# Decoder layer on one core: normed result turned amid the next pair's scores, queries turned behind the probabilities, and the work around pair 0's maximum put in another order

## The chip, the cores and the metric
One NeuronCore of a Trainium2 chip. The metric is device time in microseconds (us): the median of 3 runs before the change is 1457.38 us (1456.34 to 1457.99). Engines: PE (TensorE, matrix products), DVE (VectorE), ACT (ScalarE), POOL (GpSimd, which also issues DMAs), SP (SyncE, which issues DMAs).

## What is computed
One decoder layer over 16 sequences of 56 tokens, width 512, all in float32:

```python
x = _layernorm(x + mixer(x))            # state-space mixer: in-projection, conv, decay, out-projection
x = _layernorm(x + softmax(x @ ctx.T) @ ctx)   # ctx: 1500 keys of width 512 per sequence
x = _layernorm(x + x @ W_base.T + b + lora(x)) # 8 experts of rank 16, top 2 by a softmax router
```

The mixer takes the first 1190 us or so. The change touches what follows it: attention over 1500 keys, and the routed feed forward.

## The kernel before, in words
After the mixer the work goes by **pairs**: two sequences of 56 tokens lie in one 128-row tile, so there are 8 pairs, u = 0 to 7. The result of the mixer lies in `acc`, 7 tiles of 128 tokens. DVE sums a tile (`last_sum(t)`) and takes its statistics (`norm1_stats(t)`), POOL makes scale and shift (`ln1_scale(t)`), ACT applies them (`first_norm(t)`), and POOL's DMAs lay the tokens of a pair into `x1p` (`load_x1(u)`, three buffers, 2 or more DMAs each).

For each pair:

- PE turns `x1p` (`turn_queries`, L1345: four 128x128 transposes into PSUM bank `turn`), ACT copies it into `qT` by 16 copies (`queries`, L742).
- DVE turns the keys into `keysT` (`keys_part(u, r, half)`, L990): six parts of two transposes for a pair, r = 0 to 2 for the three loaded units of its context, half = 0 or 1 for the two halves of the width. Each transpose adds 1 to semaphore `kT_set`, 12 for a pair.
- PE makes the scores (`score`, L1454): 16 blocks, each of 8 matmuls on 32x64 parts of the array. The first 8 blocks read half 0 of the keys, the last 8 half 1. Pair 0 has its own `score_first`.
- DVE takes the maximum (`score_max`, L1085), ACT the exponential with its sum (`probs_exp`, L774).
- PE turns the probabilities (`turn_probs`, L1525, 12 transposes). DVE evacuates the first third (L1090), ACT the other two (L780). PE multiplies them with the context (`values`, L1539, 48 matmuls).
- DVE adds `x1p` to the result (`norm2_sum`, L1099) and normalises it (`norm2_stats`, POOL's `rstd2` L511, `norm2_apply` L1110) to `x2`.
- PE turns `x2` (`turn_x2`, L1499, four transposes into bank `misc`), ACT evacuates it (`x2_evac`, L768) to `x2T`, and PE makes routing and base products (`feed_forward`, L1507 and L1511). DVE routes (L1116 to L1140), PE turns the weighted low-rank rows (L1515) and adds them (`lora`, L1519), DVE normalises a third time (POOL's `rstd3` L515, L1162), and the rows are stored (`store`, L497).

Every engine does its work strictly in the order in which the program lists it, and waits at semaphores. That order is written out by hand, one loop over u for each engine. Of pair u on PE: the scores of u, `turn_x2(u - 1)`, `turn_queries(u + 1)`, `feed_forward(u - 1)`, `turn_probs(u)`, `values(u)`. The feed forward of a pair thus stands within the next pair's turn. On POOL the second norm's `rstd2(u - 1)` comes first in a turn, then `load_x1(u + 2)`. SP loads context units in order into a ring of 6 units of 2 MB; the weights of the feed forward go out on the same queue (L370), ahead of unit 6, once all seven tile sums are done.

Of the kernel before, what the change touches and what calls it, by code (L numbers as in the profile page):

```python
# [25 lines left out]
PAIRS = SEQS // 2  # L26
# [30 lines left out]
def layer_kernel(nc, A):  # L57
    ctx = ExitStack()
    with ctx:
# [323 lines left out]
        def _(pool):  # L383
# [121 lines left out]
            ln1_scale(2)  # L505
            ln1_scale(3)
            load_x1(2)
# [17 lines left out]
            for u in range(PAIRS + 1):  # L525
                if u >= 1:
                    rstd2(u - 1)
                if 1 <= u < PAIRS - 2:
                    load_x1(u + 2)
# [5 lines left out]
                if u + 4 < TT:  # L535
                    ln1_scale(u + 4)
# [7 lines left out]
        def _(act):  # L544
# [190 lines left out]
            def queries(u, blocks):  # L735
# [4 lines left out]
                for c in blocks:  # L740
                    for row in range(4):
                        last = a(qT[SQ * row:SQ * (row + 1), :, c, :], src[SQ * c:SQ * (c + 1)], ACT.Copy)  # L742
                if 3 in blocks:
                    last.then_inc(s["q_set"], 1)
# [40 lines left out]
            for t in range(1, 4):  # L785
                first_norm(t)
            for u in range(PAIRS):
# [5 lines left out]
                if 1 <= u < PAIRS - 1:  # L793
                    queries(u + 1, (0, 1))
                probs_evac(u, 1)
                probs_evac(u, 2)
                if u == 0:
                    queries(1, range(4))
                elif u + 1 < PAIRS:
                    queries(u + 1, (2, 3))  # L800
                if u + 4 < TT:
                    first_norm(u + 4)
# [8 lines left out]
        def _(dve):  # L811
# [257 lines left out]
            for t in range(1, TT):  # L1069
                last_sum(t)  # L1070
                if t < 4:
                    norm1_stats(t)
# [92 lines left out]
            for u in range(PAIRS + 1):  # L1165
# [12 lines left out]
                if following:  # L1178
                    keys_part(u + 1, 0, 0)
# [4 lines left out]
                if following:  # L1184
                    keys_part(u + 1, 0, 1)
                if u < PAIRS:
                    probs_evac(u)
                if u >= 1:
                    route(u - 1)
                if following:  # L1190
                    keys_part(u + 1, 1, 0)
# [3 lines left out]
                if following:  # L1195
                    keys_part(u + 1, 2, 0)
                    keys_part(u + 1, 2, 1)
                if u + 4 < TT:
                    norm1_stats(u + 4)
# [8 lines left out]
        def _(pe):  # L1208
# [270 lines left out]
            def score(u):  # L1479
                pe.wait_ge(s["q_set"], u + 1)  # L1480
                pe.wait_ge(s["exps_done"], u)
                pe.wait_ge(s["pT_evac0"], u)
                pe.wait_ge(s["pT_evac12"], 2 * u)
                for b in range(NB):
                    if b == 0:
                        pe.wait_ge(s["kT_set"], 12 * u + 10)
                    elif b == NB // 2:
                        pe.wait_ge(s["kT_set"], 12 * u + 12)
# [142 lines left out]
```

## Time and profile before

| | |
|---|---|
| median of 3 runs | 1457.38 us (1456.34 to 1457.99) |
| profiled execution | 1460.17 us, span 1458.4 us |
| PE busy | 1418.3 us, 97% of the span |
| DVE busy | 986.8 us, 68% |
| ACT busy | 758.7 us, 52% |
| POOL busy | 505.0 us, 35% |
| mean granted TensorE clock | 0.991 |

The span is the time from the first to the last instruction in the profile. The profiled execution is one more run of the same program with the profiler on. An engine's order of time gives start, length, engine, source line, operation, output and input tiles, and how often it is repeated without a break; in square brackets stands how long the engine was idle before it and what ended that idle time. Granted clock 1.00 is 2.4 GHz, 0.50 is 1.2 GHz. A matmul's recorded length is longer than the step from one matmul to the next, since they overlap; costs are therefore taken from start to start.

### The profile page before, as it was taken

How to read it: one execution, taken by the hardware profiler on the slowest of the kernel's cores; microseconds unless marked ns; L12 is line 12 of the kernel's file. 1: busy time of each engine (PE TensorE's matmuls, PEld its weight loads, DVE VectorE, ACT ScalarE, POOL GpSimd, SP SyncE). 2: the span in 40 equal slices, each digit the busy share in tenths (PEclk: the TensorE clock that was granted, in tenths of full speed). 3: DMA queues.
4: the chain of work that ended last, by engine and by line, in shares of the span. 5: the costliest groups of instructions: out<-in, count | busy, mean ns of one | idle time of the engine just before them, and what ended most of it. 6: DMA issues, size and time to landing. Idle time of an engine off the chain costs nothing.

```text
span 1458.4 us, 29669 instructions
## 1 busy us (share of the span) xinstructions
PE 1418.3 (97%) x12560; PEld 1160.6 (80%) x12560; DVE 986.8 (68%) x1304; ACT 758.7 (52%) x1022; POOL 505.0 (35%) x374
## 2 busy tenths in 40 slices
PE   6999999999999999999999999999999998999996
PEld 5888989898989888988898889888888854545452
DVE  5784768476847684768476747674767496888764
ACT  6775637563746274637463646364636345543340
POOL 5252425242534153415342534243424221112101
PEclk9999999999999999999999999999999998999998
DMA  5431213121312131213121322131212177566600
GB/s 166 124 106 51 86 44 99 59 86 40 100 55 87 41 99 59 82 41 99 59 83 40 100 59 87 44 99 63 74 52 70 73 277 263 191 256 266 189 29 13
DMA packets 53405, 142.57 MB, mean 98 GB/s; under 512 B 9781, under 2 KB 9909, under 8 KB 47011
## 3 DMA queue, kind: packets, MB, share of 16 engines
q1 hardware_dynamic: 51604, 137.13, 28.9%
q0 software_dynamic: 1600, 3.44, 0.7%
q8 instruction: 99, 1.62, 0.5%
q14 instruction: 32, 0.26, 0.1%
q10 hardware_dynamic: 70, 0.11, 0.0%
HBM read 136.53 MB, written 2.29 MB: 95 GB/s over the span
## 4 chain that ended last, share of the span: by engine, by line
PE 89%; DVE 6%; ACT 2%; issue 1%; POOL 1%; DMA 0%; SPq 0%; DVEq 0%; POOLq 0%; ACTq 0%
PE bank L1231 45%; PE bank L1298 20%; PE bank L1539 6%; PE bank L1454 5%; PE bank L1275 4%; PE bank L1262 4%; PE bank L1511 2%; DVE conv L863 1%; PE bank L1525 1%; DVE keysT L990 1%; PE bank L1507 1%; DVE decay L922 1%; PE bank L1285 1%; PE bank L1519 1%; PE bank L1499 0%
## 5 line engine op out<-in xcount | busy, mean ns | idle before, releaser
L1231 PE MATMUL bank<-h_hi,w_hi 128*128 128x448 f32 x1152 | 337.6, 374 | 2.7 <-DVE conv L863 2.1
L437 POOL TENSOR_TENSOR y_lo<-yg,y_hi 128x896 fp32r<-128x896 f32 x63 | 134.2, 2130 | 582.4 <-ACT y_hi L621 542.4
L1231 PE MATMUL bank<-h_lo,w_hi 128*128 128x448 f32 x1152 | 327.4, 365 | 0.0
L1231 PE MATMUL bank<-h_hi,w_lo 128*128 128x448 f32 x1152 | 326.9, 365 | 0.0
L863 DVE SCALAR_TENSOR_TENSOR conv<-bank,conv_w,conv 128x880 f32<-128x880 f32 (+2 forms) x240 | 268.0, 1117 | 84.9 <-ACT conv L594 79.1
L1231 PEld LDWEIGHTS bank<-h_hi,w_lo 128*128 128x128 f32 x1152 | 216.4, 188 | 17.4
L1231 PEld LDWEIGHTS bank<-h_lo,w_hi 128*128 128x128 f32 x1152 | 216.4, 188 | 17.1
L420 POOL TENSOR_TENSOR w_lo<-w_raw,w_hi 128x512 fp32r<-128x512 f32 x144 | 186.9, 1299 | 109.5 <-ACT w_hi L561 108.1
L1231 PEld LDWEIGHTS bank<-h_hi,w_hi 128*128 128x128 f32 x1152 | 207.9, 188 | 20.7 <-DVE conv L863 2.6
L910 DVE TENSOR_TENSOR hd_dt<-bank,dt_j 128x512 f32<-128x512 f32 x128 | 82.4, 685 | 203.3 <-PE bank L1262 203.0
L1298 PE MATMUL bank<-wo_hi,y_hi 128*128 128x512 f32 x420 | 165.3, 394 | 0.0
L621 ACT ACTIVATE y_hi<-yg 128x896 fp32r<-128x896 f32 x64 | 60.9, 951 | 200.5 <-DVE yg L890 200.2
L1298 PE MATMUL bank<-wo_lo,y_hi 128*128 128x512 f32 x420 | 163.7, 390 | 0.0
L1298 PE MATMUL bank<-wo_hi,y_lo 128*128 128x512 f32 x420 | 163.4, 389 | 0.0
L601 ACT ACTIVATE hid<-conv 128x896 f32<-128x896 f32 x64 | 61.0, 953 | 147.6 <-DVE conv L863 147.3
L444 POOL TENSOR_TENSOR sqsum<-sq,sqsum 128x896 f32<-128x896 f32 x54 | 115.1, 2131 | 0.0
L594 ACT ACTIVATE conv<-bank,conv_b,conv_w 128x896 f32<-128x896 f32 x80 | 87.1, 1088 | 30.3 <-PE bank L1231 30.2
L1298 PEld LDWEIGHTS bank<-wo_hi,y_hi 128*128 128x128 f32 x420 | 78.8, 188 | 19.3 <-issue 2.7
L1454 PE MATMUL bank<-keysT,qT 32*64 32x384 f32 (+1 forms) x2048 | 89.7, 486 | 3.0 <-issue 2.4
L1298 PEld LDWEIGHTS bank<-wo_hi,y_lo 128*128 128x128 f32 x420 | 78.8, 188 | 16.7
L1298 PEld LDWEIGHTS bank<-wo_lo,y_hi 128*128 128x128 f32 x420 | 78.9, 188 | 15.8
L561 ACT ACTIVATE w_hi<-w_raw 128x512 fp32r<-128x512 f32 x144 | 88.0, 617 | 0.0
(182 smaller groups left out, 1906.4 us busy)
## 6 DMA issues: line engine op xcount, KB each, us to landing
w_raw<-in_w_in SPq DMA_DIRECT2D x144, 256.0 KB, 2.9
decay<-cs_scratch SPq DMA_DIRECT2D x128, 196.0 KB
ring_a<-in_context SPq DMA_DIRECT2D x24, 1024.0 KB, 7.2
ring_b<-in_context SPq DMA_DIRECT2D x21, 1024.0 KB
wo_raw<-in_w_out SPq DMA_DIRECT2D x64, 256.0 KB, 2.7
ring_b<-in_context SPq DMA_DIRECT2D x3, 896.0 KB
acc<-in_x SPq DMA_DIRECT2D x1, 1792.0 KB, 8.9
out<-z POOLq DMA_DIRECT2D x14, 112.0 KB, 3.9
```

What stands on the lines that cost most here:

```text
L420: g_.tensor_tensor(w_lo[:, slot, :], w_raw[:, slot, :], w_hi[:, slot, :].bitcast(f32), ALU.subtract).then_inc(s["w_low"], 1)
L437: g_.tensor_tensor(y_lo[:, c % 4, :], yg[:, c % 2, :], y_hi[:, c % 4, :].bitcast(f32), ALU.subtract).then_inc(s["y_low"], 1)
L444: g_.tensor_tensor(out=sqsum[:], in0=sq[:], in1=sqsum[:], op=ALU.add).then_inc(s["sqsum_done"], 1)
L561: a(w_hi[:, idx % 3, :], w_raw[:, idx % 3, :], ACT.Copy).then_inc(s["w_high"], 1)
L594: a(seqs(conv[:, m % 2, :]), bank_seqs(proj[idx % 2]), ACT.Identity, bias=conv_b[:, bass.ds(col, 1)], scale=conv_w[:, bass.ds(col, 1), TAP ...
L601: a(real(dst), seqs(conv[:, m % 2, :]), ACT.Silu).then_inc(s["silu_done"], 1)
L863: v.scalar_tensor_tensor(out=dst[:, :, sh:LEN], in0=src[:, :, 0:LEN - sh], scalar=conv_w[:, bass.ds(col, 1), TAPS - 1 - sh], in1=dst[:, :, ...
L910: v.tensor_tensor(hd_dt[:, 4 * r:4 * r + 4, :].rearrange("p q (h d) -> p q h d", h=2), yt[:, r, :].rearrange("p (q h d) -> p q h d", q=4, ...
L1231: last = mm(place, w[:, k * P:(k + 1) * P], x[:, k, half * HALF:(half + 1) * HALF], start=(k == 0 and i == 0), stop=(k == KT - 1 and i == 2))
L1298: last = mm(ob[:, b, :], y[:, c, tok], w[:, c, :], start=(c == 0 and i == 0), stop=(c == 3 and i == 2))
L1454: last = mm(scores[PAD * q:PAD * (q + 1), row, :].rearrange("p (j i) -> p j i", i=SQ)[:, :, 0:n], qT[lo:lo + SQ, b // 4, b % 4, PAD * q:PA ...
L1539: last = mm(pv[PAD * q:PAD * (q + 1), :], probsT[0:KP, KB * r + j, PAD * q:PAD * (q + 1)], piece(KR * u + r)[0:KP, q, j * DM:(j + 1) * DM] ...
```

## The change
On PE, `turn_x2(u - 1)` moves from behind the 16 score blocks of pair u to between blocks 11 and 12, and `turn_queries(u + 1)` from ahead of `feed_forward` to behind `turn_probs`. On ACT the 16 copies of `queries` are no longer split around the evacuation of the probabilities; all 16 stand behind it. On DVE, in pair 0, the maximum comes ahead of the sums of tiles 4 to 6, of the statistics of tiles 2 and 3 and of pair 1's first keys; pair 1's keys are turned by halves (all of half 0, then all of half 1), and its scores ask for 6 of the 12 transposes at first, where the other pairs ask for 10. The statistics, scale, norm and `load_x1` of the later tiles and pairs move back: tile u + 2 in turn u, where it was tile u + 4, and `load_x1(u + 2)` stands at the end of POOL's turn, behind `ln1_scale(u + 2)`, where it stood behind `rstd2`.

```diff
 # POOL
             load_x1(0)
             ln1_scale(1)
             load_x1(1)
-            ln1_scale(2)
-            ln1_scale(3)
-            load_x1(2)
...
             for u in range(PAIRS + 1):
                 if u >= 1:
                     rstd2(u - 1)
-                if 1 <= u < PAIRS - 2:
-                    load_x1(u + 2)
                 if u >= 2:
                     rstd3(u - 2)
                     store(u - 2)
                 if u >= 1:
                     add_bias(u - 1)
-                if u + 4 < TT:
-                    ln1_scale(u + 4)
+                if u + 2 < TT:
+                    ln1_scale(u + 2)
+                if u < PAIRS - 2:
+                    load_x1(u + 2)
 # ACT
             first_norm(0)
             first_queries()
-            for t in range(1, 4):
-                first_norm(t)
+            first_norm(1)
             for u in range(PAIRS):
...
-                if 1 <= u < PAIRS - 1:
-                    queries(u + 1, (0, 1))
                 probs_evac(u, 1)
                 probs_evac(u, 2)
-                if u == 0:
-                    queries(1, range(4))
-                elif u + 1 < PAIRS:
-                    queries(u + 1, (2, 3))
-                if u + 4 < TT:
-                    first_norm(u + 4)
+                if u + 1 < PAIRS:
+                    queries(u + 1)
+                if u + 2 < TT:
+                    first_norm(u + 2)
 # DVE
-            for t in range(1, TT):
-                last_sum(t)
-                if t < 4:
-                    norm1_stats(t)
+            last_sum(1)
+            norm1_stats(1)
+            last_sum(2)
+            last_sum(3)
...
-                if following:
+                if following and u >= 1:
                     keys_part(u + 1, 0, 0)
                 if u < PAIRS:
                     score_max(u)
                 if u >= 1:
                     route_logits(u - 1)
                 if following:
-                    keys_part(u + 1, 0, 1)
+                    keys_part(u + 1, 0, 1 if u >= 1 else 0)
                 if u < PAIRS:
                     probs_evac(u)
                 if u >= 1:
                     route(u - 1)
+                if u == 0:
+                    keys_part(1, 1, 0)
+                    keys_part(1, 2, 0)
+                    for t in range(4, TT):
+                        last_sum(t)
                 if following:
-                    keys_part(u + 1, 1, 0)
+                    if u == 0:
+                        keys_part(1, 0, 1)
+                    else:
+                        keys_part(u + 1, 1, 0)
                     keys_part(u + 1, 1, 1)
                 if u >= 1:
                     hw_evac(u - 1)
                 if following:
-                    keys_part(u + 1, 2, 0)
+                    if u >= 1:
+                        keys_part(u + 1, 2, 0)
                     keys_part(u + 1, 2, 1)
-                if u + 4 < TT:
-                    norm1_stats(u + 4)
+                if u == 0:
+                    norm1_stats(2)
+                if 0 < u <= TT - 3:
+                    norm1_stats(u + 2)
                 if u < PAIRS:
                     norm2_sum(u)
 # PE
             def score(u):
...
                     if b == 0:
-                        pe.wait_ge(s["kT_set"], 12 * u + 10)
+                        pe.wait_ge(s["kT_set"], 12 * u + (6 if u == 1 else 10))
                     elif b == NB // 2:
                         pe.wait_ge(s["kT_set"], 12 * u + 12)
+                    if b == 12:
+                        turn_x2(u - 1)
                     last = score_block(b)
...
                 else:
                     score(u)
                 if u >= 1:
-                    turn_x2(u - 1)
-                if u >= 1:
-                    if u + 1 < PAIRS:
-                        turn_queries(u + 1)
                     feed_forward(u - 1)
                 for r in range(KR):
                     turn_probs(u, r)
-                if u == 0:
-                    turn_queries(1)
+                if u + 1 < PAIRS:
+                    turn_queries(u + 1)
                 values(u, 0)
```

## Rows read from the trace of the kernel before

**Rows 1.** The page: PE's busy time and share; the score matmuls.

```profile
PE 1418.3 (97%) x12560; PEld 1160.6 (80%) x12560; DVE 986.8 (68%) x1304; ACT 758.7 (52%) x1022; POOL 505.0 (35%) x374
...
L1454 PE MATMUL bank<-keysT,qT 32*64 32x384 f32 (+1 forms) x2048 | 89.7, 486 | 3.0 <-issue 2.4
```

**Rows 2.** Order of time on PE, pair 0 to pair 1's scores.

```profile
1207.52 2.82 PE L1525 MATMUL bank<-ident,probs 128*128 128x128 f32 x12 [6.64 <-ACT probs L774]
1210.13 1.06 PE L1345 MATMUL bank<-ident,x1p 128*128 128x128 f32 x4
...
1222.51 10.63 PE L1454 MATMUL bank<-keysT,qT 32*64 32x384 f32 x256
```

**Rows 3.** Order of time on DVE, pair 0.

```profile
1199.81 2.07 DVE L979 SCALAR_TENSOR_TENSOR acc<-part,rg,acc 128x512 f32<-128x512 f32 x3
1201.79 2.36 DVE L990 STREAM_TRANSPOSE keysT<-ring_b 128x1024 f32<-128x1024 f32 x2
1204.08 1.72 DVE L1085 TENSOR_REDUCE smalls<-bank 128x1 f32<-128x1536 f32 x1
...
1208.67 0.69 DVE L1090 COPY probs<-bank 128x512 f32<-128x512 f32 x1 [0.60 <-PE bank L1525]
1209.28 9.12 DVE L990 STREAM_TRANSPOSE keysT<-ring_b 128x1024 f32<-128x1024 f32 x8
```

**Rows 4.** Order of time on ACT, pair 0.

```profile
1205.83 1.54 ACT L774 ACTIVATE probs<-bank,smalls 128x1536 f32<-128x1536 f32 x1
...
1211.23 9.59 ACT L742 ACTIVATE qT<-bank 32x512 f32<-32x512 f32 x16 [0.26 <-PE bank L1345]
```

**Rows 5.** Tile x1p on POOL, DMAs of pair 1: ns min/median/max.

```profile
L490 POOL DMA_DIRECT2D x1p<-acc x3: 518/538/570, 1200.4 to 1201.5; - x3
...
DMA to landing us min/median/max: 5.5/5.7/7.1
```

**Rows 6.** Stretches: length, busy PE, PEld, DVE, ACT, POOL; clock, DMA, GB/s.

```profile
1202.80:1213.04 10.24, 5.52 (x22) 3.96 (x24) 9.64 (x10) 7.46 (x11) 2.38 (x6) 0.50 0.90 305
1214.00:1223.00 9.00, 9.00 (x56) 2.88 (x60) 5.75 (x10) 7.50 (x13) 0.75 (x2) 1.00 0.70 266
```

**Rows 7.** Order of time on PE: pair 2, pair 6's gap, pair 7.

```profile
1252.27 11.01 PE L1454 MATMUL bank<-keysT,qT 32*64 32x384 f32 x256
1263.20 0.66 PE L1499 MATMUL bank<-ident,x 128*128 128x128 f32 x4
...
1264.55 1.19 PE L1507 MATMUL bank<-waT,x2T 128*128 128x136 f32 x8 [0.25 <-ACT x2T L768]
...
1269.01 1.47 PE L1525 MATMUL bank<-ident,probs 128*128 128x128 f32 x12
1270.49 7.09 PE L1539 MATMUL bank<-ring_a,probs 125*64 125x512 f32 x32
1277.51 0.33 PE L1515 MATMUL bank<-ident,hw 128*128 128x128 f32 x1
1277.77 3.65 PE L1539 MATMUL bank<-ring_a,probs 125*64 125x512 f32 x16
...
1383.78 3.79 PE L1454 MATMUL bank<-keysT,qT 32*64 32x384 f32 x44 [2.44 <-issue]
...
1417.20 0.66 PE L1499 MATMUL bank<-ident,x 128*128 128x128 f32 x4
1418.54 1.19 PE L1507 MATMUL bank<-waT,x2T 128*128 128x136 f32 x8 [0.69 <-ACT x2T L768]
```

**Rows 8.** Order of time on ACT, POOL, DVE, start of pair 2.

```profile
1254.98 0.81 ACT L732 ACTIVATE acc<-acc,shift,rstd 128x512 f32<-128x512 f32 x1 [7.49 <-POOL shift L471]
...
1256.11 0.55 POOL L511 TENSOR_TENSOR smalls<-smalls,epsc 128x1 f32<-128x1 f32 x1 [1.17 <-DVE smalls L1106]
1256.62 1.76 POOL L490 DMA_DIRECT2D x1p<-acc  x3
...
1256.70 0.55 DVE L1110 TENSOR_SCALAR x<-x,smalls 128x512 f32<-128x512 f32 x1
```

More of the change, by code:

```diff
@@ L733, in first_norm, with queries @@
                   scale=rstd1[:, t:t + 1]).then_inc(s["x1_set"], 1)
-            def queries(u, blocks):
+            def queries(u):
                 act.wait_ge(s["q_tr"], u + 1)
@@ L739, in queries @@
                 src = turn.rearrange("p (k t) -> p k t", k=KT)
-                for c in blocks:
+                for c in range(4):
                     for row in range(4):
                         last = a(qT[SQ * row:SQ * (row + 1), :, c, :], src[SQ * c:SQ * (c + 1)], ACT.Copy)
-                if 3 in blocks:
-                    last.then_inc(s["q_set"], 1)
+                last.then_inc(s["q_set"], 1)
             def first_queries():
@@ L1477, in score_first @@
                 last.then_inc(s["s_mm"], 1)
[L1479 to L1485, printed above, removed]
-                        pe.wait_ge(s["kT_set"], 12 * u + 10)
-                    elif b == NB // 2:
-                        pe.wait_ge(s["kT_set"], 12 * u + 12)
-                    last = score_block(b)
-                    if b % 8 == 7:
-                        last.then_inc(s["s_mm"], 1)
             def turn_x2(u):
@@ L1500, in turn_x2, with score @@
                 last.then_inc(s["x2_tr"], 1)
+            def score(u):
+                pe.wait_ge(s["q_set"], u + 1)
+                pe.wait_ge(s["exps_done"], u)
+                pe.wait_ge(s["pT_evac0"], u)
+                pe.wait_ge(s["pT_evac12"], 2 * u)
+                for b in range(NB):
+                    if b == 0:
+                        pe.wait_ge(s["kT_set"], 12 * u + (6 if u == 1 else 10))
+                    elif b == NB // 2:
+                        pe.wait_ge(s["kT_set"], 12 * u + 12)
+                    if b == 12:
+                        turn_x2(u - 1)
+                    last = score_block(b)
+                    if b % 8 == 7:
+                        last.then_inc(s["s_mm"], 1)
             def feed_forward(u):
```

## The prediction

> **What bounds the kernel now.** I read the page's engine shares first: PE is busy 97% of the span [rows 1], so only what stands on PE or makes it idle counts. Then PE's order of time in the attention stage, which starts at 1188 us. There PE idles in three ways. Once, for 6.64 us, before the probabilities of pair 0 are turned (L1525) [rows 2]. Once per later pair, before the routing product L1507, which waits for ACT's evacuation of the turned normed result (x2T): 0.25 us shown behind the query transposes, 0.69 us in pair 7, which has none [rows 7]. And once for 2.44 us within the scores of pair 6, where the profile names no waiter but "issue" [rows 7]. DVE's order of time tells the first one. Scores of pair 0 ended at 1207.52 - 6.64 = 1200.88, but the maximum L1085 starts only at 1204.08: three tile sums (from 1199.81) and two key transposes (from 1201.79, 2.36 us) stand ahead of it [rows 3]. The profiled execution took 1460.17 us (span 1458.4); the runs' median is 1457.38. All sums are differences, made on the profiled one and taken off both.
>
> **Part 1, maximum of pair 0.** Sums 4 to 6, the statistics of tiles 2 and 3, and the first key transposes leave the place ahead of the maximum. DVE is free before 1199.8, so the end of the scores (1200.88) releases it, 0.05 us later: 1200.93 for 1204.08, 3.15 us earlier. ACT drops two tile norms that stood between its queries and the exponential; its table load is done long before 1202.6. The exponential, the turned probabilities and PE all follow: 3.15 us gained, if nothing else comes late. Three things could.
> (a) Behind the probabilities PE turns pair 1's queries, which need x1p of pair 1. Its three DMAs are issued from 1200.4 to 1201.5 and land 5.5 to 7.1 us later [rows 5], the last at about 1208.6. PE wanted it at 1210.13 and will want it at 1206.98. Issue does not move (tile 1's statistics and norm keep their places). Late, it leaves only 1210.13 - 1208.65 = 1.5 us of the 3.15. But SP loads the feed-forward weights (1.8 MB) only after the last tile sum, which now lies behind two key parts: they leave this stretch. So do the three x1p DMAs of pair 2. With them gone I expect the landing near 1206.5, no wait; ends kept 1.5 and 3.15.
> (b) Keys of pair 1. On DVE: maximum to 1202.65, one part to 1204.95, the copy of probabilities (its PE part now at 1204.4, copy 1.15 us later as before) to 1206.2, two parts of 2.28 (8 transposes take 9.12) to 1210.8, three sums (2.07) to 1212.9, three parts to 1219.7, statistics to 1220.8 [rows 3]. Scores of pair 1 start at 1222.51 - 3.15 = 1219.36 [rows 2]: the six first-half transposes they now ask for are done 8.6 us before, and the second half, wanted some 5.3 us into the scores, 5 us before. The old wait for ten of twelve would have cost nothing much either, since all twelve are there at 1219.7. Halves alone are worth 0 to 0.3; I take 0.
> (c) The queries on ACT (16 copies, 9.59 us [rows 4]) start as before right behind PE's transposes; they shift with them.
> The weights go out at about 1213, before context unit 6 on SP's queue; the four issues hold SP some 3 us, so unit 6 starts about when it did. Its keys are wanted from 1224.7, and DVE has idle time behind them. POOL's bias addition and PE's feed forward want the weights after 1226. Hidden.
>
> **Part 2, the clock.** From 1202.80 to 1213.04 the granted clock is 0.50, the lower of 1.2 and 2.4 GHz; PE had idled for 1.9 us when it fell and had worked for 5.5 us when it rose [rows 2, 6]. Price: 1207.52 to 1222.51 is 14.99 us. At full clock the same work is 1.47 (12 transposes), 0.44 (4 more at 0.11) and 48 value matmuls at 7.02/32 = 0.219, 10.53; together 12.44 [rows 7]. So 2.55 us are lost. The new idle time of 3.5 us starts at the same point, so the fall stays; only the rise could come sooner after PE resumes. 0 to 2.55; I take 0.2, since the one row at hand shows a rise 5.5 us after work resumed, which would cost the same again.
>
> **Part 3, x2 turned amid the scores (pairs 1 to 7).** Before, from the start of these four transposes to L1507 is 1264.55 - 1263.20 = 1.35 us, and 1.34 in pair 7 (1417.20 to 1418.54) [rows 7]: the evacuation chain sets both. After, evacuation hides behind blocks 12 to 15 (a quarter of 10.9, 2.7 us, against 1.35 from transposes to routing product). PE pays the transposes, 0.44, the query transposes in pairs 1 to 6 behind the probabilities, 0.44, and a second pair of changes of tile shape. The nearest row: one transpose set amid the values takes 1277.77 - 1277.51 = 0.26 for 0.11 of work, 0.15 for both changes. The other near end: from the last probability transpose to the first value 0.27 instead of 0.11, so 0.16 for one change, 0.32 for two. I take 0.24. Gain 1.35 - 0.88 - 0.24 = 0.23 in each of six pairs, 1.34 - 0.44 - 0.24 = 0.66 in the seventh: 2.0; ends 1.5 and 2.6.
> The Trainium skill, TensorEngine Tiling (Array Packing), Key Properties, says that changing the tiling mode drains TensorE, which speaks against this move. The inserted transpose agrees that a change costs something, at 0.15 for two. The rival "full drain" below is what that rule could come to.
>
> **Part 4, queries behind the probabilities, copies in one piece.** With T the end of scores, L1507 now starts at T + 0.1 and the probabilities are turned from T + 4.6 (1269.01 - 1264.55 = 4.46 on [rows 7]). The exponential ends at T + 3.6: DVE's maximum 1.72, ACT 1.54 [rows 3, 4], ACT no longer evacuating in between. So 1.0 us of cover; if it is gone each us costs a us. ACT: exponential, two copies of probabilities until T + 7, sixteen query copies until T + 16.6. The next scores start at T + 4.6, plus 1.3 and 0.6 for transposes with the change, 10.8 for values with the inserted transpose, and 1.1 for two low-rank matmuls (at (4.46 - 0.9)/8 = 0.44 each, the pace of L1511, and a change): T + 18.4, so 1.8 us of cover. Cost 0.
>
> **Part 5, POOL and the later x1p loads.** In pairs 1 to 4 statistics, scale, ACT's norm and three x1p DMAs now come ahead of the second norm's rstd2 on POOL. Queued behind them are rstd2, then DVE's application of the norm, PE's transposes, rstd3, the next keys and the maximum. Pair 2 (scores from S = 1252.27 [rows 7]): ACT's norm ends at 1255.79, DMAs take 1.76, rstd2 0.55, application 0.55 [rows 8]: 1258.8, S + 6.5. Before it was 1257.25. Block 12 starts at S + 8.2, so 1.7 us of cover. Behind that, rstd3 is hardly later, since the DMAs stood ahead of it before too. Cost 0.
>
> **Sum.** 3.15 + 0.2 + 2.0 = 5.35 us. Own time 1460.17 - 5.35 = 1454.8; median 1457.38 - 5.35 = 1452.0.
>
> **Rivals.**
> *x1p of pair 1 late.* For: 1208.6 before. Against: the DMAs that leave. Gain 1.5 + 0.2 + 2.0 = 3.7, 1453.7. Chance 0.15.
> *Full drain.* Each added change of shape costs one matmul's 0.48 us (L1454's mean [rows 1]), 0.96 a pair: six times 1.35 - 0.88 - 0.96 = -0.49, and -0.06: -3.0. Gain 3.15 + 0.2 - 3.0 = 0.3, 1457.1. Against: the 0.26 row. Chance 0.07.
> *Normed result late at block 12 (slower).* PE stops amid the scores for rstd2 behind POOL's DMAs. With POOL's chain more than 1.7 us longer than worked out it decides; each further us costs 4 (pairs 1 to 4). It would be slower from 1.4 us beyond that point (5.35/4) on; at 2.5 beyond, 1457.4 - 5.4 + 10 = 1462. For: five steps on three engines in a row. Against: 1.7 us of cover, and DVE comes earlier by the 1.1 us that PE no longer waits. Chance 0.06.
> *Issue stall moves.* The 2.44 us of pair 6, and 1.2 or so of lower clock after it, show no cause, and pair 2's scores (1252.27 to 1263.20) have no such gap. It could vanish (1448.4) or come twice (1455.6). I leave it as it is; 0.05 each way.
> *The clock rises at once or never falls.* Gain 7.7, 1449.7. Chance 0.07.
> The forecast as it stands has 0.55.
>
> **Numbers.** What a measurement can tell from no change is 0.2%, 2.9 us. Likeliest 1452.0. From the ends, 1.5 + 0 + 1.5 gives 1454.4 and 3.15 + 2.55 + 2.6 gives 1449.1; with the stall's two ways and some of the drain 1448.5 to 1456.6. Outside lie full drain and the late normed result, 0.13, and little below. Faster by over 2.9: forecast, clock, most of late x1p and most of the stall, 0.77. Same: drain, the rest of these, 0.15. Slower 0.08.
>
> **What would show it.** Right: L1085 of pair 0 within 0.1 us of the scores' end; PE's idle time ahead of L1525 near 3.5; no wait at L1345 in pair 1's turn; L1507 never waiting for x2T except after the last pair; four transposes plus their changes 0.6 to 0.8 us amid each score. Wrong: an idle row at L1345 or L1499, scores grown by over 1.0 us, L1525 waiting for the exponential in pairs 1 to 7, or L1454 waiting for ACT's qT.

## The result, and the profile after

Over 20 runs each the changed kernel takes 1454.93 us (1452.27 to 1457.19) and the kernel before 1458.33 us (1456.34 to 1461.17): ratio 0.9976, interval 0.997 to 0.9982, so 3.4 us faster (2.6 to 4.4). The prediction said 5.35 us faster. Direction and range held; 2 us of the gain did not come. The profiled execution of the changed kernel took 1453.95 us, span 1451.9.

PE's order of time in the changed kernel, from pair 0's probabilities to pair 2's scores. Line numbers have moved: L1456 are the scores, L1487 the turned normed result, L1347 the turned queries, L1529 the probabilities, L1543 the values, L1511 the routing product, L1515 the base product. In these stages a matmul that isn't a transpose stands in the trace as two records: the 128 of a pair's scores as x256, the 24 of the values as x48; a transpose is one.

```profile
1204.41 2.41 PE L1529 MATMUL bank<-ident,probs 128*128 128x128 f32 x12 [3.59 <-ACT probs L770]
1207.95 1.12 PE L1347 MATMUL bank<-ident,x1p 128*128 128x128 f32 x4 [1.13 <-DMA x1p<-acc]
1209.00 11.85 PE L1543 MATMUL bank<-ring_a,probs 125*64 125x512 f32 x48
1220.77 6.68 PE L1456 MATMUL bank<-keysT,qT 32*64 32x384 f32 x153
1227.71 2.15 PE L1456 MATMUL bank<-keysT,qT 32*64 32x384 f32 x39 [0.26 <-issue]
1229.79 0.66 PE L1487 MATMUL bank<-ident,x 128*128 128x128 f32 x4
1230.38 2.82 PE L1456 MATMUL bank<-keysT,qT 32*64 32x384 f32 x64
1233.13 1.19 PE L1511 MATMUL bank<-waT,x2T 128*128 128x136 f32 x8
...
1251.35 8.36 PE L1456 MATMUL bank<-keysT,qT 32*64 32x384 f32 x192
```

The idle time ahead of the probabilities is 3.59 us instead of 6.64 [rows 2]. Then comes something that was not there before: 1.13 us of waiting for x1p at L1347. Scores of pair 1 start at 1220.77 for 1222.51, 1.74 us earlier and not 3.35. They are then cut once more, 0.26 us at "issue", and pair 2's scores start at 1251.35 for 1252.27: of 1.74 us only 0.92 are left a pair later.

An undisturbed pair, and pair 6's gap, in the same view:

```profile
1340.62 7.98 PE L1456 MATMUL bank<-keysT,qT 32*64 32x384 f32 x192
1348.54 0.66 PE L1487 MATMUL bank<-ident,x 128*128 128x128 f32 x4
1349.12 2.82 PE L1456 MATMUL bank<-keysT,qT 32*64 32x384 f32 x64
1351.88 1.19 PE L1511 MATMUL bank<-waT,x2T 128*128 128x136 f32 x8
...
1370.10 7.98 PE L1456 MATMUL bank<-keysT,qT 32*64 32x384 f32 x192
...
1380.44 2.18 PE L1456 MATMUL bank<-keysT,qT 32*64 32x384 f32 x48 [0.95 <-issue]
```

L1511 follows the scores without a wait in every pair but after the last. From 1340.62 to 1370.10 pair 5's turn takes 29.48 us; in the kernel before the shortest took 29.69. In pair 6 the gap at "issue" is 0.95 us where it was 2.44 [rows 7].

DVE's and ACT's order of time, answering to [rows 3] and [rows 4]:

```profile
1200.93 1.76 DVE L1076 TENSOR_REDUCE smalls<-bank 128x1 f32<-128x1536 f32 x1 [3.48 <-PE bank L1456]
...
1210.29 2.04 DVE L970 SCALAR_TENSOR_TENSOR acc<-part,rg,acc 128x512 f32<-128x512 f32 x3
1212.25 6.87 DVE L981 STREAM_TRANSPOSE keysT<-ring_b 128x1024 f32<-128x1024 f32 x6
```

```profile
1202.72 1.54 ACT L770 ACTIVATE probs<-bank,smalls 128x1536 f32<-128x1536 f32 x1 [1.36 <-DVE smalls L1076]
...
1209.10 9.58 ACT L739 ACTIVATE qT<-bank 32x512 f32<-32x512 f32 x16 [1.65 <-PE bank L1347]
```

The maximum starts at 1200.93 as predicted, 0.1 us after the scores' end; the sums of tiles 4 to 6 now start at 1210.29.

The x1p DMAs of pair 1 (tile view, ns min/median/max, then who waited) and the clock (stretch, length, busy PE, PEld, DVE, ACT, POOL, clock, DMA share, GB/s), answering to [rows 5] and [rows 6]:

```profile
L490 POOL DMA_DIRECT2D x1p<-acc x3: 518/555/570, 1200.4 to 1201.5; - x3
...
  PE bank L1347: 1.1, 1
...
DMA to landing us min/median/max: 5.2/5.5/6.4
```

```profile
1200.00:1204.88 4.88, 1.29 (x28) 0.62 (x13) 3.95 (x3) 2.98 (x4) 1.62 (x3) 1.00 0.99 405
1204.88:1211.71 6.83, 5.70 (x22) 3.12 (x22) 6.64 (x9) 3.76 (x7) 0.00 (x0) 0.50 0.11 35
```

The last piece lands at 1207.9, 6.4 us after its issue. The clock is again at the lower of its two levels, for 6.83 us, and stays there into the values. It fell at 1204.88, when PE had already resumed.

Where the 6.5 us between the two spans (one trace each) lie, by the starts of the scores:

| turn of pair | before, us | changed, us | difference |
|---|---|---|---|
| 0 (1188.5 to pair 1's scores) | 33.99 | 32.31 | -1.7 |
| 1 | 29.76 | 30.58 | +0.8 |
| 2 to 5, four turns | 119.83 | 118.75 | -1.1 |
| 6 | 34.60 | 30.67 | -3.9 |
| 7 and the end | 51.74 | 51.14 | -0.6 |

One trace of each kernel is a thin base for turn 0. Five of the kernels below have pair 0's maximum as early and no context unit held or matmuls added. In these five traces and the changed kernel's own, turn 0 takes 30.9 to 33.5 us (mean 32.5), the x1p wait is 0.7 to 1.4 us, and the low stretch of the clock is 3.4, 6.8 or 10.2 us long. A second trace with the old order of pair 0 (the turned transposes alone) has 33.0 us and a low stretch of 6.8 us. So the 1.74 us by which pair 1's scores start earlier is a difference of two single traces, which moves by more than a microsecond with the clock alone.

### The profile page after: what moved, and what is told of

It reads as the page before. It is cut to its first block, busy times and chain, and to the rows that moved or that the text cites. A ratio compares the mean times of both kernels' runs of the same rounds, so it can differ in the third digit from the quotient of the medians.

```text
span 1451.9 us, 29663 instructions
## 1 busy us (share of the span) xinstructions
PE 1417.0 (98%) x12560; PEld 1156.1 (80%) x12560; DVE 986.8 (68%) x1304; ACT 759.3 (52%) x1022; POOL 504.3 (35%) x374
## 3 DMA queue, kind: packets, MB, share of 16 engines
q0 software_dynamic: 1600, 3.44, 0.7%
## 4 chain that ended last, share of the span: by engine, by line
PE 90%; DVE 5%; ACT 2%; issue 1%; DMA 1%; POOL 1%; SPq 0%; DVEq 0%; POOLq 0%; ACTq 0%
PE bank L1233 46%; PE bank L1300 20%; PE bank L1543 6%; PE bank L1456 5%; PE bank L1277 4%; PE bank L1264 4%; PE bank L1515 2%; DVE conv L854 1%; ACT qT L753 1%; PE bank L1511 1%; DVE decay L913 1%; PE bank L1529 1%; PE bank L1287 1%; PE bank L1523 1%; DMA x1p<-acc 0%
## 5 line engine op out<-in xcount | busy, mean ns | idle before, releaser
L591 ACT ACTIVATE conv<-bank,conv_b,conv_w 128x896 f32<-128x896 f32 x80 | 87.1, 1088 | 30.2 <-PE bank L1233 30.1
L1456 PE MATMUL bank<-keysT,qT 32*64 32x384 f32 (+1 forms) x2048 | 89.7, 479 | 1.7 <-issue 1.2
```

Source lines behind the costliest of these rows:

```text
L591: a(seqs(conv[:, m % 2, :]), bank_seqs(proj[idx % 2]), ACT.Identity, bias=conv_b[:, bass.ds(col, 1)], scale=conv_w[:, bass.ds(col, 1), TAP ...
L1456: last = mm(scores[PAD * q:PAD * (q + 1), row, :].rearrange("p (j i) -> p j i", i=SQ)[:, :, 0:n], qT[lo:lo + SQ, b // 4, b % 4, PAD * q:PA ...
```

## The experiments

All ratios are against runs of the kernel before on the same chip, whose medians were 1457.9 to 1458.3 us; the changed kernel's own ratio is 0.9976 (0.997 to 0.9982). "S1" and "S2" are the starts of pair 1's and pair 2's scores in the trace.

**Pair 0's order without the turned transposes.** PE's list as before, all else as changed:

```diff
-                    if b == 12:
-                        turn_x2(u - 1)
...
                 if u >= 1:
+                    turn_x2(u - 1)
+                    if u + 1 < PAIRS:
+                        turn_queries(u + 1)
                     feed_forward(u - 1)
...
```

> The changed kernel with PE's order of pairs 1 to 7 put back: the normed result is turned behind the scores and the next queries ahead of the feed forward; pair 0's order, the keys by halves, and the later norms and x1p loads stay as changed. Theory (gains of the two places add up): pair 0's turn alone is worth what the two traces show, 1222.51 - 1220.77 = 1.7 us, so 1.7 us under the kernel before; L1347 waits some 1.1 us for x1p in pair 0, and L1511 waits for x2T again, 0.25 us a pair. Rival (the turned pairs carry it all, and pair 0's gain is given back later, by DVE or POOL): no faster than the kernel before by more than 0.5 us.

1458.36 us, ratio 1.0004 (0.9995 to 1.0013): no gain. S1 was 1219.17, earlier than in the changed kernel, since the clock was low for only 3.4 us in this trace. Then PE's waits, in total, times and longest:

```profile
PE bank L1347 <- DMA x1p<-acc: 4.3, 5, 1.6
```

L1347 waits for x1p in five pairs, 4.3 us in all: 1.1 in pair 0, 1.6 in pair 1's turn, and up to 0.65 later. The kernel before loads x1p two tiles ahead and never waits there. So the change's late loads (behind statistics and norm) cost nothing only because the same change lets the queries be turned some 6 us later. My sum had priced these edits one by one; they are not independent.

**The turned transposes without pair 0's order.** The kernel before with PE's new order and the 16 copies in one piece:

```diff
+                    if b == 12:
+                        turn_x2(u - 1)
...
-                    turn_x2(u - 1)
-                if u >= 1:
-                    if u + 1 < PAIRS:
-                        turn_queries(u + 1)
                     feed_forward(u - 1)
                 for r in range(KR):
                     turn_probs(u, r)
-                if u == 0:
-                    turn_queries(1)
+                if u + 1 < PAIRS:
+                    turn_queries(u + 1)
...
```

> The kernel before with PE's order of pairs 1 to 7 alone changed: normed result turned between blocks 11 and 12, queries turned behind the probabilities, their copies in one piece on ACT. Pair 0's turn and POOL's order are those of before. Theory: 0.2 us in each of six pairs and 0.6 in the last, 1.85 us under the kernel before; PE idle 6.6 us ahead of pair 0's probabilities as before. Rival (changes of tile shape amid the scores cost as much as the wait they hide): no difference, and all of the measured gain is pair 0's.

1455.03 us, ratio 0.9978 (0.9969 to 0.9987): 2.9 us faster by the medians, 1.9 to 4.5 by the ratio, about what the whole change brings. Undisturbed turns take 29.48, the last 0.58 less. S2 is 1251.25, the changed kernel's 1251.35, and the whole change's ratio (0.9976) can't be told from this one. Pair 0's part of the change is thus worth nothing that these runs can tell. The gain is more than the 1.85 expected: pair 6's turn takes 30.68 us here for 34.60, and that recurs in every trace with this order (below).

**The last context unit held behind x1p.**

```diff
             for unit in range(KR, RING):
+                if unit == RING - 1:
+                    sp.wait_ge(x1_loaded[1], x1_landed(1))
                 load_unit(unit)
```

> The changed kernel, but SP issues the last of pair 1's three context units (2 MB) only once x1p of pair 1 has landed. Theory (the x1p DMAs land 5.5 to 6.5 us after their issue because context loads keep the DMA engines busy until about 1205 us): x1p of pair 1 lands 2 to 4 us after issue, before 1205.5; the wait of 1.13 us at L1347 is gone; DVE's keys of that unit wait some 2 us without cost; 1.1 us under the changed kernel, about 4.5 under the one before. Rival (the landing time is what three small DMAs from POOL cost in any traffic): landing 5.5 us or more after issue, the wait stays, no gain. Second rival (DVE's wait for the held unit passes through to the second half of pair 1's scores): slower than the changed kernel.

1453.18 us, ratio 0.9968 (0.9955 to 0.998); the changed kernel's interval overlaps with this one. The same three DMAs:

```profile
L492 POOL DMA_DIRECT2D x1p<-acc x3: 518/555/570, 1200.2 to 1201.3; - x3
...
DMA to landing us min/median/max: 1.9/2.2/2.2
```

2.2 us instead of 5.5, same shapes, same queue, issue times within 0.2 us. So the landing time is the context loads' doing, and my assumption that the weights' absence would be enough was the error: in the changed kernel the context units keep the DMA engines busy (share 0.94 from 1188 to 1200, 0.99 from 1200 to 1204.88, and 0.11 only behind that). PE's order of time:

```profile
1204.25 2.75 PE L1531 MATMUL bank<-ident,probs 128*128 128x128 f32 x12 [3.60 <-ACT probs L772]
...
1218.24 6.68 PE L1458 MATMUL bank<-keysT,qT 32*64 32x384 f32 x153
1225.87 2.15 PE L1458 MATMUL bank<-keysT,qT 32*64 32x384 f32 x39 [0.95 <-issue]
...
1237.06 1.53 PE L1531 MATMUL bank<-ident,probs 128*128 128x128 f32 x12 [1.11 <-ACT probs L772]
...
1250.87 8.76 PE L1458 MATMUL bank<-keysT,qT 32*64 32x384 f32 x192
```

S1 is 2.5 us earlier than in the changed kernel (the clock was low for 3.4 us here, which is part of it), S2 only 0.5: pair 1's turn takes 32.63 us. An issue gap of 0.95 and 1.11 us for the exponential stand in it. DVE shows why:

```profile
1213.24 2.03 DVE L972 SCALAR_TENSOR_TENSOR acc<-part,rg,acc 128x512 f32<-128x512 f32 x3
...
1231.33 2.37 DVE L983 STREAM_TRANSPOSE keysT<-ring_a 128x1024 f32<-128x1024 f32 x2 [3.40 <-DMA ring_a<-in_context]
```

The held unit pushes the sums to 1213.24, hence the weights to 1215.3, hence context unit 6 behind them: DVE waits 3.40 us for it, and the maximum comes late. The theory holds for the landing. The second rival holds in part: DVE's wait does reach PE, though one unit further on than it said, and the kernel isn't slower for it.

**The transposes back at the end of the scores**, queries still behind the probabilities:

```diff
-                    if b == 12:
-                        turn_x2(u - 1)
...
                 if u >= 1:
+                    turn_x2(u - 1)
                     feed_forward(u - 1)
```

> The changed kernel with the four transposes of the normed result put back behind block 15; the queries stay behind the probabilities. Theory: PE then waits for the evacuation with nothing beside it, 1.34 us from the transposes to L1511's first matmul for 0.77 us now, 0.57 in each of seven pairs: 4.0 us over the changed kernel, about 0.6 over the one before. Rival (the scores' length absorbs it, since issue stalls in them come out otherwise): under 2 us over the changed kernel.

1459.52 us, ratio 1.0008 (0.9999 to 1.0017): 4.6 us over the changed kernel's median, and not told from the kernel before. L1509 waits 0.69 us for x2T in all eight turns (5.5 us in all, the row below), and an undisturbed turn takes 30.06, 0.58 more. Pair 6's turn is back at 34.14. PE's waits again:

```profile
PE bank L1509 <- ACT x2T L764: 5.5, 8, 0.7
```

With the queries moved behind the probabilities, transposes at the end of the scores leave the whole evacuation on PE; moved amid the scores they hide it.

**PE kept at work in pair 0.** Seven matmuls of `ident` by `qT`, 512 columns, ahead of `turn_probs(0)`:

```diff
+                if u == 0:
+                    for _ in range(7):
+                        mm(turn[:, :], ident[:], qT[:, 0, :, :].rearrange("p c t -> p (c t)"), start=True, stop=True)
                 for r in range(KR):
                     turn_probs(u, r)
```

> The changed kernel with seven added 512-column matmuls (identity by the queries, into the bank of the next query transposes, read by nobody) between pair 0's scores and its probabilities, so PE works through most of the 3.6 us in which it was idle. Theory (the lower clock at the start of pair 1's queries and values comes from that idle time, and costs 2.3 us): granted clock 1.00 until the values end, the twelve transposes take 1.5 us for 2.4, the values 10.5 for 11.8; but x1p of pair 1 still lands at 1207.9, so the wait at L1347 grows to 2 us, and pair 1's scores start at 1219.0 for 1220.8. Rival (the added work delays the probabilities by as much, or the clock falls all the same): pair 1's scores at 1220.8 or later. For the whole kernel: 1.8 us under the changed one, unless pair 1's turn takes it back as it did where the scores started earlier.

1452.58 us, ratio 0.9966 (0.9954 to 0.9979). I had sized the added work wrongly, at 0.43 us each, which is the step of one record:

```profile
1201.11 6.28 PE L1557 MATMUL bank<-qT,ident 128*128 128x512 f32 x14
1207.22 1.47 PE L1529 MATMUL bank<-ident,probs 128*128 128x128 f32 x12
...
1209.06 10.52 PE L1543 MATMUL bank<-ring_a,probs 125*64 125x512 f32 x48
1219.51 6.04 PE L1456 MATMUL bank<-keysT,qT 32*64 32x384 f32 x139
```

It took 6.1 us (0.87 each, recorded as two instructions), 2.5 more than the idle time it was to fill. That is the pace of the base product L1515: four matmuls of 512 columns, x8, in 3.44 us. Even so S1 is 1.26 us earlier: transposes 1.3, values 10.45 for 11.77 us, clock 1.00 until the last turn. So the low clock of pair 0 costs about what was worked out. Pair 1's turn again grew, to 31.49. DVE waits 2.93 us for unit 6 there, but no wait of PE in that turn names DVE or ACT; two gaps at "issue", 0.63 and 0.60 us, stand in it instead.

**Sums ahead of two key parts.**

```diff
                 if u == 0:
+                    for t in range(4, TT):
+                        last_sum(t)
                     keys_part(1, 1, 0)
                     keys_part(1, 2, 0)
-                    for t in range(4, TT):
-                        last_sum(t)
```

> The changed kernel with the sums of tiles 4 to 6 put ahead of the key parts (1, 1, 0) and (1, 2, 0) on DVE, so that SP sends the feed-forward weights some 4.5 us earlier, at about 1207.8. Theory (pair 1's turn takes 30.6 us instead of 29.75 since the weights, sent at 1212.4, push context units 6 to 8 and the refill of PE's instructions back into the scores of pair 1): the weights land by 1214, unit 6 by 1223.5, the issue stall at matmul 153 of pair 1's scores is gone, pair 1's turn 29.8; 0.8 us under the changed kernel. x1p of pair 1 lands as before, at 1207.9. Rival (the stall comes from where the instruction block ends, and is there in any traffic): pair 1's turn stays at 30.6, no difference.

1453.73 us, ratio 0.997 (0.9961 to 0.9979). The weights went at 1207.9 and pair 1's turn took 29.82 us, without an issue gap, both as expected. The median is 1.2 us under the changed kernel's, and the intervals do not tell the two apart.

**Both: sums first and the unit held.** The edit of SP from the experiment with the held unit (`sp.wait_ge`) and that of DVE from the one just above, together:

```diff
+                    sp.wait_ge(x1_loaded[1], x1_landed(1))
...
                 if u == 0:
+                    for t in range(4, TT):
+                        last_sum(t)
                     keys_part(1, 1, 0)
...
```

> The changed kernel with both: sums first, and the last context unit of pair 1 held until x1p of pair 1 has landed. Holding the unit alone brought pair 1's scores forward to 1218.2 but lengthened its turn to 32.6, with unit 6 landing at 1231.3 and DVE waiting 3.4 us for it. Theory: the weights go out at 1208 behind the held unit, unit 6 lands by 1224, pair 1's scores start at 1218.2 to 1218.5 and its turn takes 29.8 to 30.2; 2.5 us under the changed kernel. Rival (what pair 0 gains is always taken back in pair 1, by a bound of the context loads): pair 2's scores start at 1250.9 to 1251.4 as in every kernel so far, no gain over holding the unit alone.

1451.32 us, ratio 0.9956 (0.9943 to 0.9968), clear of the changed kernel's interval: about 3 us faster than it. S1 is 1216.66, 1.5 us better than expected, since the clock did not fall in this trace; S2 is 1247.86, so there is no bound at 1250.9. But pair 1's turn took 31.2:

```profile
1216.66 7.98 PE L1458 MATMUL bank<-keysT,qT 32*64 32x384 f32 x192
1226.30 0.66 PE L1489 MATMUL bank<-ident,x 128*128 128x128 f32 x4 [1.66 <-DVE x L1103]
...
1247.86 7.98 PE L1458 MATMUL bank<-keysT,qT 32*64 32x384 f32 x190
```

```profile
1223.47 1.60 POOL L492 DMA_DIRECT2D x1p<-acc  x3 [1.14 <-ACT acc L731]
1225.09 0.58 POOL L510 TENSOR_TENSOR smalls<-smalls,epsc 128x1 f32<-128x1 f32 x1
```

This is the prediction's slower rival, in place and mechanism: PE stands 1.66 us at L1489, ahead of block 12, for the second norm, whose rstd2 on POOL stands behind 1.60 us of x1p DMAs. In pair 2 of the changed kernel it was 1.7 us short of happening.

**rstd2 first**, in addition:

```diff
                 if u >= 1:
                     rstd2(u - 1)
+                if 1 <= u < PAIRS - 1:
+                    load_x1(u + 1)
...
-                if u < PAIRS - 2:
-                    load_x1(u + 2)
```

> The kernel with sums first and the unit held, and on POOL each later x1p load put right behind the second norm's rstd2 instead of ahead of it (rstd2 of pair 0, x1p of pair 2, and so on). Without this PE stood 1.66 us ahead of pair 1's inserted transposes (L1489), for DVE's application of the norm, which waited for rstd2 behind 1.60 us of x1p DMAs on POOL. Theory: that wait is gone, pair 1's turn is 29.6 for 31.2 us and pair 2's scores start at 1246.2; 1.6 us under the kernel with the two edits alone (1451.3), 1449.7. x1p loads come 0.6 us later, against some 5 us of cover behind the probabilities: no wait at L1349. Rival (the wait came from the statistics ahead of it on DVE, not from POOL): L1489 waits 1 us or more still.

```profile
1223.73 0.54 POOL L510 TENSOR_TENSOR smalls<-smalls,epsc 128x1 f32<-128x1 f32 x1 [1.16 <-DVE smalls L1099]
1224.23 1.76 POOL L492 DMA_DIRECT2D x1p<-acc  x3
```

```profile
1204.62 2.19 PE L1531 MATMUL bank<-ident,probs 128*128 128x128 f32 x12 [3.59 <-ACT probs L772]
...
1218.60 8.12 PE L1458 MATMUL bank<-keysT,qT 32*64 32x384 f32 x192
...
1248.21 8.57 PE L1458 MATMUL bank<-keysT,qT 32*64 32x384 f32 x192
```

The wait is gone and pair 1's turn takes 29.61 us as expected. But the median is 1451.15 us, ratio 0.9957 (0.9944 to 0.9969), 0.2 us better and not 1.6, which the intervals do not tell from nothing. In this trace the clock fell in pair 0 (transposes 2.0 us for 1.4), and S1 is 1218.60; the same 3.59 us of idle time did it here and not there. The mean granted clocks of all runs say that this differs from run to run: 0.994 to 0.996 in the five runs of the kernel above, 0.994 or 0.995 in the five of this one, but 0.996 in all fifteen runs of the three kernels with added matmuls in pair 0. Whether that is all that hid the 1.6 us is not shown.

**The same with PE kept at work** (three added matmuls in pair 0, two ahead of the last turn's transposes):

```diff
+                if u == 0:
+                    for _ in range(3):
+                        mm(turn[:, :], ident[:], qT[:, 0, :, :].rearrange("p c t -> p (c t)"), start=True, stop=True)
...
+            for _ in range(2):
+                mm(turn[:, :], ident[:], qT[:, 0, :, :].rearrange("p c t -> p (c t)"), start=True, stop=True)
             turn_x2(PAIRS - 1)
```

> The same with three added 512-column matmuls between pair 0's scores and its probabilities (seven took 6.1 us, so three take 2.6 of the 3.6 us idle) and two, 1.75 us, in the 2.2 us idle ahead of the last pair's transposes. The added matmuls write a bank that nobody reads then. Theory (the lower clock of the last turn comes from that idle time): L1513 of the last turn takes 1.2 us for 2.1, and in pair 0 the clock stays at 1.00 in every run, while without them it depended on the run; 1 us under the kernel without them. Rival (the clock falls in the last turn all the same, from the two waits of 0.7 and 1.2 us that stay): no difference beyond 0.3 us.

1450.8 us, ratio 0.9953 (0.994 to 0.9967), the lowest median, though the intervals don't tell it from the kernels with sums first and the unit held; S2 is 1246.81, and the clock stayed at 1.00 in pair 0. Pair 6's gap, behind 192 and 10 records of its scores, and then the last turn, in PE's and DVE's order of time:

```profile
1373.28 0.88 PE L1458 MATMUL bank<-keysT,qT 32*64 32x384 f32 x10
1375.68 1.69 PE L1458 MATMUL bank<-keysT,qT 32*64 32x384 f32 x34 [1.52 <-issue]
...
1429.35 1.19 PE L1513 MATMUL bank<-waT,x2T 128*128 128x136 f32 x8 [0.69 <-ACT x2T L766]
...
1436.90 0.47 PE L1521 MATMUL bank<-ident,hw 128*128 128x128 f32 x1 [2.92 <-DVE hw L1133]
```

```profile
1431.83 1.79 DVE L1115 TENSOR_SCALAR smalls<-smalls 128x8 f32<-128x8 f32 x1
```

L1513 is at full clock, 1.19 us for 2.18 without the added work, and the routing starts 0.75 us sooner, counted from pair 7's scores. It comes to nothing in this trace: DVE's L1115, eight columns wide, takes 1.79 us here (1.02 in the trace without, 0.23 in the other pairs), PE waits 2.92 us for the routing, and the clock falls there. That long L1115 is not the added work's doing: two kernels that have none (transposes back at the end, keys not by halves) show it at 1.8 us with the same wait of 2.9. The rival has it right that the clock falls in the last turn all the same; what the added matmuls are worth without a long L1115 is not shown.

**Sums first, the unit held and PE kept at work**, with `load_x1` where the changed kernel has it:

```diff
+                if u == 0:
+                    for _ in range(7):
+                        mm(turn[:, :], ident[:], qT[:, 0, :, :].rearrange("p c t -> p (c t)"), start=True, stop=True)
                 for r in range(KR):
...
```

> Sums first, unit held, and the seven added matmuls that keep PE at work between pair 0's scores and its probabilities. Theory: with x1p landed by 1203.5 nothing stands between the full clock and its gain: transposes 1204.3 to 1205.8, queries, values to 1216.9, pair 1's scores start 1.3 to 2 us before those of the kernel with sums first and unit held. The last query copies on ACT end at about 1217, so the scores may wait 0.2 us for them. 4 us under the changed kernel in all. Rival (as above, a bound in pair 1 takes it back): pair 2's scores not before 1250.5.

1451.05 us, ratio 0.9957 (0.9944 to 0.9971), with seven added matmuls: too many again, so S1 was 1219.10, later than without them. S2 at 1248.91 is ahead of the rival's 1250.5.

**Two sets of two transposes.**

```diff
-                    if b == 12:
-                        turn_x2(u - 1)
+                    if b in (11, 12):
+                        turn_x2(u - 1, range(2 * (b - 11), 2 * (b - 11) + 2))
```

> The changed kernel with the four transposes of the normed result in two sets, two between blocks 10 and 11 and two between 11 and 12: one more pair of changes of tile shape in each of seven scores. Theory (a pair of changes costs 0.33 us: from the last matmul of block 11 to the first of block 12 there are 1.00 us, of which 0.44 are transposes and some 0.3 the usual step): scores of an undisturbed pair take 11.2 us from first to last start for 10.84. Rival (a set costs its drain whatever its length, about a matmul's 0.48 us each way): 11.8.

```profile
1312.25 7.34 PE L1456 MATMUL bank<-keysT,qT 32*64 32x384 f32 x176
1319.52 0.44 PE L1487 MATMUL bank<-ident,x 128*128 128x128 f32 x2
1319.89 0.89 PE L1456 MATMUL bank<-keysT,qT 32*64 32x384 f32 x16
1320.71 0.44 PE L1487 MATMUL bank<-ident,x 128*128 128x128 f32 x2
1321.08 2.82 PE L1456 MATMUL bank<-keysT,qT 32*64 32x384 f32 x64
```

Scores take 11.17 us from first to last start for 10.84: 0.33 us for one more pair of changes of shape, as expected. There is one time, 1457.0 us, too few to compare. The same difference can be read from the changed kernel and the one before: their undisturbed scores take 10.84 and 10.08 us, 0.76 for a set, less 0.44 for four transposes. That is 0.16 us for each change, a third of one score record's 0.48 us. The Trainium skill, TensorEngine Tiling (Array Packing), Key Properties, says that a change of tiling mode drains TensorE. The trace agrees in that each change has a cost.

**Keys of pair 1 not by halves.**

```diff
-                        pe.wait_ge(s["kT_set"], 12 * u + (6 if u == 1 else 10))
+                        pe.wait_ge(s["kT_set"], 12 * u + 10)
```

with the parts in the order 00, 01, 10, sums, 11, 20, 21.

> The changed kernel with the keys of pair 1 turned part by part instead of by halves (order 00, copy of probabilities, 01, 10, sums, 11, 20, 21), and its scores asking for ten of the twelve transposes at first, as in the other pairs. Theory: the tenth is done at about 1216.9 and pair 1's scores start at 1220.8, so nothing waits and nothing changes; the sums of tiles 4 to 6 and the weights stand where they stood. Rival (PE's start hangs by the keys): pair 1's scores start later, and idle time shows ahead of them.

1453.89 us, ratio 0.9971 (0.9961 to 0.998), no different from the changed kernel. No idle time ahead of pair 1's scores; S1 was 1221.35, with the clock low for 10.2 us. The halves are worth nothing that these runs can tell.

## Why the prediction was right in sign and range, and 2 us too high

- **Maximum of pair 0 (part 1): right where it starts, wrong in what it is worth.** 3.15 us earlier, and PE's idle time shorter by 3.05. But pair 0's order without the turned transposes gained nothing (ratio 1.0004), where waits for late x1p loads took back what it gave, and beside them it adds nothing that can be told (0.9976 for 0.9978).
- **x1p of pair 1 (part 1 a): the step that failed.** "I expect the landing near 1206.5, no wait": it landed at 1207.9, and PE waited 1.13 us. The rival with its 1.5 us was the case. The held unit showed the cause: context units on SP's queue, not the weights.
- **Clock (part 2): 0.2 us expected, -0.2 measured, and it is no fixed term.** From the first turned probability to pair 1's scores the changed kernel takes 16.36 us; less 1.13 of waiting and the 12.44 of work at full clock, 2.8 us are lost, for 2.55 before. "The fall stays" failed: it came 4.1 us after the scores' end, for 1.9 before, and the rise 7.3 us after PE resumed, for 5.5. That the low stretch was 6.83 us and not 10.24 is not the change's doing: three of the other kernels with the changed order of pair 0 have 10.24, and the old order has 6.83 too (turned transposes alone). S1 came 3.11 - 1.13 - 0.24 = 1.74 us earlier in this trace, and not 3.35.
- **Keys and weights (part 1 b): "Hidden" was wrong.** Keys were in time (all at 1219.1, predicted 1219.7). But pair 1's turn took 0.8 us more, an effect that the sum did not have. With early weights it isn't there, in the kernel before and in six others (29.6 to 29.8, apart from the rstd2 wait). Of seven traces with late weights four have an issue gap in pair 1's scores and three do not, so that the weights' traffic is behind it is likely and not shown.
- **Turned transposes (part 3): right.** 0.21 us a pair for 0.23, and 0.6 for 0.66 in the last turn, though that turn scatters by a microsecond from trace to trace. The changes of shape cost 0.33 where I took 0.24 (my upper end was 0.32), and the queries cost 0.37 where I took 0.44.
- **Parts 4 and 5: right.** Query copies end at 1249.2, 2.1 us before pair 2's scores (1.8 predicted). The second norm is applied 6.6 us after their start (6.5 predicted), 1.7 us before it is wanted.
- **Left out: pair 6.** The gap at "issue" in its scores is 2.0 to 2.9 us (start to start) with a fall of the clock behind it in all three traces without transposes amid the scores, turn 33.8 to 34.6 us. In the eleven with them it is 1.2 to 2.0 in nine and 0.3 to 0.6 in the two with seven added matmuls, turn 30.2 to 31.8. I held it for something that could vanish or come twice; it goes with PE's list. The medians give it less than the traces do: the turned transposes alone brought 2.9 us, where 1.85 and this would be about 5.

What these gaps are, the traces nearly say. A gap keeps its place in PE's list. Pair 6's stands behind 212 records of the scores; with four transposes ahead of it, behind 208 (205 where they stand in two sets); with three added matmuls in pair 0 (6 records) as well, behind 202; with seven (14 records), behind 194. The one in pair 1 moves likewise, from 153 to 139. And the DMA records hold a queue named `instruction`, in pieces of 16 KB: ahead of each of these eighteen gaps (fourteen in pair 6, four in pair 1) a piece landed 1.3 to 1.7 us before PE went on. In pair 1 it landed 5.4 to 6.3 us after the scores' start in the four traces with a gap, and 4.0 to 4.7 us after it in the ten without. That points to PE waiting for its own instructions; no run moved those loads alone, so it is not shown.

By the traces the sum of the named steps is 1.74 - 0.82 + 1.85 = 2.8 us, with a part of pair 6's gap on top, against 3.4 (2.6 to 4.4) measured. That the forecast held in direction and range is in part luck. It took 3.35 us from pair 0, for which the medians show nothing, alone or beside the rest, and 2.0 from the turned transposes, which alone brought 2.9 with the help of a gap that the sum left as it was.

## What to carry to other kernels

When an engine is freed earlier, ask of everything it will want next when it arrives, and what else is in the DMA queues at that time: 224 KB of DMAs on the path can be held up by megabytes that nobody needs yet. Holding one such unit back and sending the weights early brought about 3 us more, nearly as much as the whole change; holding it back alone isn't told from the changed kernel. Price edits that move a load later and its use later together, not one by one. And test the gain one stage further on: here three kernels reached pair 1 1.3 to 2.5 us earlier than the changed one and pair 2 at most 0.8. A gap that no wait explains may belong to a place in the engine's list, which every insertion ahead of it shifts.

## What was not expected of the hardware

- Three DMAs from POOL (224 KB in all) land 1.9 to 2.3 us after issue with the context load held back, and 5.2 to 6.4 us after it beside that load in the changed kernel.
- After the same 3.59 us of idle time the granted clock stayed at 1.00 in one kernel's trace and fell to 0.50 for 3.4, 6.8 or 10.2 us in others.
- A 512-column matmul of float32 took 0.87 us (seven in 6.1) and stands in the trace as two records of 0.43.
- An eight-column DVE instruction (L1115, L1113 or L1118) took 1.0 to 1.8 us in the last turn of twelve kernels, 0.56 in the last turn of the other two (the one before and the one with pair 0's order alone), and 0.23 in other turns. The cause is open.
- Gaps of PE that no semaphore explains keep their place in its list of instructions, and end 1.3 to 1.7 us after a 16 KB piece of the `instruction` queue has landed.
